# Adaptive-layernorm block on eight cores: FFN size-test tiles spread over the attention units, two FFN tiles in a free buffer, five output stores on two queues

### What does this kernel compute?

```python
# x: (8, 512, 512); per core one element (512, 512); 16 heads of 128, FFN width 1408
mod = (silu(c) @ wmod).reshape(8, 6, 1, 512)
sa, ca, ga, sb, cb, gb = (mod[:, i] for i in range(6))
ga, gb = sign(ga) * max(|ga|, 0.25), sign(gb) * max(|gb|, 0.25)
h = layernorm(x) * (1 + ca) + sa
q, k, v = split(h @ w_qkv)                         # 16 heads
probs = softmax(q @ k.T / sqrt(128))
values = einsum('bhqk,bhkd->bhkd', probs, v)       # column sums of probs times v
x = x + ga * (values @ w_o)
h = layernorm(x) * (1 + cb) + sb
W = lambda wq, s: (wq - 128) * s[:, None]          # int32 weights, a scale per row
x = x + gb * ((silu(h @ W(gate).T) * (h @ W(up).T)) @ W(down).T)
```

### Which lines change?

Three things are changed. (1) `wo_raw` has three buffers, and the size test's tiles are loaded one a unit from unit 2 on, each behind that unit's `wo` loads. (2) FFN tiles 4 and 5 are loaded for the FFN into `wqkv_raw` as soon as the last head's weights have been split; tiles 6 to 9 take the four buffers of `w_int` after tiles 0 to 3, and tile 10 the one of tile 4. (3) The output leaves as five stores, three from SyncE and two from ScalarE; the last tile is stored in two halves.

```diff
+SPARE = 2
+WO_RAW = 3
+SP_STORES, ACT_STORES = (0, 2, 4), (1, 3)
+FIRST_LOAD = 2
...
-        wo_raw = sb("wo_raw", [P, 2, D], f32)
+        wo_raw = sb("wo_raw", [P, WO_RAW, D], f32)
...
+        spare = wqkv_raw[:, :, :, :, :].rearrange("p b a k n -> p b (a k n)").bitcast(i32)
...
+        def ffn_raw(t):
+
+            slot = t if t < RAW + SPARE else t - RAW - SPARE
+            return raw[:, slot, :] if slot < RAW else spare[:, slot - RAW, :]
+
+        def wait_ffn_raw(engine, t):
+
+            if t < RAW:
+                engine.wait_ge(d_int[t], 16 * int_loads(t))
+            elif t < RAW + SPARE:
+                engine.wait_ge(d_spare[t - RAW], 16)
+            elif t < 2 * RAW + SPARE:
+                engine.wait_ge(d_int[t - RAW - SPARE], 16 * (int_loads(t - RAW - SPARE) + 1))
+            else:
+                engine.wait_ge(d_spare[t - 2 * RAW - SPARE], 32)
+
+        def store(engine, n):
+
+            t, cols = PIECES[n]
+            if n in POOL_ADDS:
+                engine.wait_ge(s_fin_pool, POOL_ADDS.index(n) + 1)
+            else:
+                engine.wait_ge(s_fin_dve, DVE_ADDS.index(n) + 1)
+            engine.dma_start(out_v[t, :, cols], res[:, t, cols]).then_inc(d_out[n], 16)
...
-            load_wo(0)
-            load_wo(1)
+            for h in range(WO_RAW):
+                load_wo(h)
...
-                if u == FIRST_CHECK - 1:
+                for h in WO_IN_UNIT.get(u, []):
+                    if h + WO_RAW < HEADS:
+                        sp.wait_ge(s_wolo, h + 1)
+                        load_wo(h + WO_RAW)
+                n = u - FIRST_LOAD
+                if n == 0:
                     sp.wait_ge(s_cols, KT)
                     sp.wait_ge(s_part, KT)
-                    for n in range(RAW):
-                        load_int(CHECKED[n])
-                n = u - FIRST_CHECK + RAW
                 if RAW <= n < HT:
                     sp.wait_ge(s_square, n - RAW + 1)
+                if 0 <= n < HT:
                     load_int(CHECKED[n])
-                for h in WO_IN_UNIT.get(u, []):
-                    if h + 2 < HEADS:
-                        sp.wait_ge(s_wolo, h + 1)
-                        load_wo(h + 2)
-            for t in range(RAW, HT):
-                sp.wait_ge(s_guhi, 2 * (t - RAW + 1))
-                sp.wait_ge(s_dhi, t - RAW + 1)
-                sp.wait_ge(s_gulo, 2 * (t - RAW + 1))
-                sp.wait_ge(s_dlo, t - RAW + 1)
-                load_int(t)
-            for t in range(ST):
...
-                sp.dma_start(out_v[t, :, :], res[:, t, :]).then_inc(d_out[t], 16)
...
+            sp.wait_ge(s_wqklo, 2 * HEADS)
+            sp.wait_ge(s_wvlo, HEADS)
+            for t in range(RAW, RAW + SPARE):
+                sp.dma_start(ffn_raw(t), wffn[t, :, :]).then_inc(d_spare[t - RAW], 16)
+            for t in range(RAW + SPARE, HT):
+                before = t - RAW - SPARE
+                sp.wait_ge(s_guhi, 2 * (before + 1))
+                sp.wait_ge(s_dhi, before + 1)
+                sp.wait_ge(s_gulo, 2 * (before + 1))
+                sp.wait_ge(s_dlo, before + 1)
+                if before < RAW:
+                    sp.dma_start(ffn_raw(t), wffn[t, :, :]).then_inc(d_int[before], 16)
+                else:
+                    sp.dma_start(ffn_raw(t), wffn[t, :, :]).then_inc(d_spare[before - RAW], 16)
+            for n in SP_STORES:
+                store(sp, n)
...
             def gate_up_weights(t):
-                act.wait_ge(d_int[t % RAW], 16 * int_loads(t))
+                wait_ffn_raw(act, t)
...
                     gate_up_weights(t + AHEAD - 1)
+            for n in ACT_STORES:
+                store(act, n)
```

More of the change, by code:

```diff
@@ L148, in adaln_block @@
         d_w0 = [sem(f"d_w0_{a}") for a in "qkv"]
-        d_wo = [sem(f"d_wo{i}") for i in range(2)]
+        d_wo = [sem(f"d_wo{i}") for i in range(WO_RAW)]
         d_int = [sem(f"d_int{i}") for i in range(RAW)]
-        d_out = [sem(f"d_out{t}") for t in range(ST)]
+        d_spare = [sem(f"d_spare{i}") for i in range(SPARE)]
+        d_out = [sem(f"d_out{n}") for n in range(len(PIECES))]
         s_const, s_ones, s_cs = sem("s_const"), sem("s_ones"), sem("s_cs")
@@ L186, in int_loads @@
         def int_loads(tile):
-            checked = sum(1 for t in CHECKED if t % RAW == tile % RAW)
-            return checked + (0 if tile < RAW else tile // RAW)
+            return sum(1 for t in CHECKED if t % RAW == tile % RAW)
+        def ffn_raw(t):
[17 more added lines that the diff above has]
+            engine.dma_start(out_v[t, :, cols], res[:, t, cols]).then_inc(d_out[n], 16)
         def e_done(group):
@@ L243, in load_wo @@
             def load_wo(h):
-                sp.dma_start(wo_raw[:, h % 2, :], wo[h * DH:(h + 1) * DH, :]).then_inc(d_wo[h % 2], 16)
+                sp.dma_start(wo_raw[:, h % WO_RAW, :], wo[h * DH:(h + 1) * DH, :]).then_inc(d_wo[h % WO_RAW], 16)
             def load_int(tile):
@@ L302, in _ @@
-            for t in range(ST):
[L303 to L307, removed]
-                sp.dma_start(out_v[t, :, :], res[:, t, :]).then_inc(d_out[t], 16)
-            for t in range(ST):
-                sp.wait_ge(d_out[t], 16)
+            sp.wait_ge(s_wqklo, 2 * HEADS)
@@ L312, in _ @@
+            for n in SP_STORES:
+                store(sp, n)
+            for n in range(len(PIECES)):
+                sp.wait_ge(d_out[n], 16)
         @block.gpsimd
@@ L340, in gate_wo @@
                 pool.wait_ge(s_rowdone, 1)
-                pool.wait_ge(d_wo[h % 2], 16 * (h // 2 + 1))
-                pool.tensor_tensor(wo_raw[:, h % 2, :], wo_raw[:, h % 2, :], gates[:, GATE_A, :], ALU.mult).then_inc(s_wogate, 1)
+                pool.wait_ge(d_wo[h % WO_RAW], 16 * (h // WO_RAW + 1))
+                pool.tensor_tensor(wo_raw[:, h % WO_RAW, :], wo_raw[:, h % WO_RAW, :], gates[:, GATE_A, :], ALU.mult).then_inc(s_wogate, 1)
             def split_wo(h):
                 pool.wait_ge(s_wohi, h + 1)
-                pool.tensor_tensor(wo_hl[:, h % SLOTS, LO, :], wo_raw[:, h % 2, :], as_f32(wo_hl[:, h % SLOTS, HI, :]),
+                pool.tensor_tensor(wo_hl[:, h % SLOTS, LO, :], wo_raw[:, h % WO_RAW, :], as_f32(wo_hl[:, h % SLOTS, HI, :]),
                                    ALU.subtract).then_inc(s_wolo, 1)
@@ L429, in wo_hi @@
                     act.wait_ge(s_e, e_done(h // GROUP - 2))
-                act.activation(wo_hl[:, h % SLOTS, HI, :], wo_raw[:, h % 2, :], ACT.Copy).then_inc(s_wohi, 1)
+                act.activation(wo_hl[:, h % SLOTS, HI, :], wo_raw[:, h % WO_RAW, :], ACT.Copy).then_inc(s_wohi, 1)
             def q_hi(h):
@@ L499, in gate_up_weights @@
                 if t % AHEAD < 2:
-                    act.activation(w_hl[:, t % AHEAD, HI, 0:2 * D], raw[:, t % RAW, 0:2 * D], ACT.Copy,
+                    act.activation(w_hl[:, t % AHEAD, HI, 0:2 * D], ffn_raw(t)[:, 0:2 * D], ACT.Copy,
                                    bias=-ZERO_POINT).then_inc(s_guhi, 2)
@@ L503, in gate_up_weights @@
                     for a in range(2):
-                        act.activation(ffn_weights(t, a, HI), raw[:, t % RAW, a * D:(a + 1) * D], ACT.Copy,
+                        act.activation(ffn_weights(t, a, HI), ffn_raw(t)[:, a * D:(a + 1) * D], ACT.Copy,
                                        bias=-ZERO_POINT).then_inc(s_guhi, 1)
@@ L511, in down_weights @@
                     act.wait_ge(s_sum, HEADS)
-                act.activation(ffn_weights(t, 2, HI), raw[:, t % RAW, 2 * D:3 * D], ACT.Copy,
+                act.activation(ffn_weights(t, 2, HI), ffn_raw(t)[:, 2 * D:3 * D], ACT.Copy,
                                bias=-ZERO_POINT).then_inc(s_dhi, 1)
@@ L827, in lo_part @@
             def lo_part(t, a):
-                return dve.scalar_tensor_tensor(ffn_weights(t, a, LO), raw[:, t % RAW, a * D:(a + 1) * D], -ZERO_POINT,
+                return dve.scalar_tensor_tensor(ffn_weights(t, a, LO), ffn_raw(t)[:, a * D:(a + 1) * D], -ZERO_POINT,
                                                 as_f32(ffn_weights(t, a, HI)), ALU.add, ALU.subtract)
```

### What does the profiler show before the change?

How to read it: one execution, slowest core, us unless ns; L and a number is a source line. 1 busy time by engine, 2 the same in 40 slices (tenths; PEclk the granted TensorE clock), 3 DMA queues, 4 the chain that set the end, 5 groups by cost and what they waited for, 6 DMA issues and landing times.

```text
span 329.0 us, 4196 instructions; the slowest of 8 cores (320.5 to 329.0 us)
## 1 busy us (share of the span) xinstructions
PE 317.4 (96%) x1454; PEld 267.1 (81%) x1454; DVE 212.9 (65%) x363; ACT 176.2 (54%) x335; POOL 150.6 (46%) x130
## 2 busy tenths in 40 slices
PE   7899999999979999999999999999999998999994
PEld 7898888888858888888888888888877897888883
DVE  2769878776755677388885638475686964633335
ACT  3143584677356856464785765756692432635210
POOL 1335364999278565564767467561920110000003
PEclk9658889999999988999999999999999999999999
DMA  6996442156949516451534520201000008543003
GB/s 173 306 302 199 109 127 67 64 126 166 295 153 312 206 55 176 176 194 32 191 111 146 182 76 0 65 0 34 0 0 3 0 0 231 182 163 99 0 1 132
DMA packets 12551, 39.90 MB, mean 121 GB/s; under 512 B 1776, under 2 KB 1776, under 8 KB 12016
## 3 DMA queue, kind: packets, MB, share of 16 engines
q1 hardware_dynamic: 12528, 39.60, 39.0%
HBM read 38.55 MB, written 1.05 MB: 120 GB/s over the span
## 4 chain that ended last, share of the span: by engine, by line
PE 76%; DMA 8%; POOL 6%; DVE 3%; issue 2%; ACT 2%; SPq 1%; DVEq 0%; POOLq 0%; ACTq 0%
PE bank L885 67%; DMA wo_raw<-wo 4%; POOL w_hl L325 3%; DMA w_int<-wffn 2%; DMA w_int<-wmod_cols 2%; POOL wo_raw L342 2%; PE bank L958 2%; PE bank L1009 2%; PE bank L901 2%; PE bank L1105 1%; DVE prob_sum L657 1%; POOL wo_hl L346 1%; POOL sum_hl L386 1%; SPq L247 1%; PE bank L992 1%
## 5 line engine op out<-in xcount | busy, mean ns | idle before, releaser
L885 PE MATMUL bank<-hT_hl,w_hl 128*128 128x512 f32 (+1 forms) x676 | 157.4, 389 | 1.5 <-ACT w_hl L500 1.5
L885 PEld LDWEIGHTS bank<-hT_hl,w_hl 128*128 128x128 f32 x676 | 126.7, 193 | 27.0 <-ACT w_hl L500 1.8
L325 POOL TENSOR_TENSOR w_hl<-wqkv_raw,w_hl 128x512 fp32r<-128x512 f32 x48 | 62.3, 1312 | 39.6 <-ACT w_hl L416 35.4
L885 PE MATMUL bank<-wo_hl,v_hl 128*128 128x512 f32 x208 | 50.5, 393 | 0.0
L641 DVE TENSOR_REDUCE neg_max<-bank 128x1 f32<-128x512 f32 x64 | 43.7, 691 | 8.6 <-PE bank L885 8.0
L885 PE MATMUL bank<-k_hl,q_hl 128*128 128x512 f32 x192 | 47.0, 394 | 0.0
L445 ACT ACTIVATE bank<-bank,neg_max 128x512 f32<-128x512 f32 x60 | 39.6, 660 | 12.8 <-DVE neg_max L641 12.8
L885 PEld LDWEIGHTS bank<-wo_hl,v_hl 128*128 128x128 f32 x208 | 39.3, 190 | 8.1
L885 PEld LDWEIGHTS bank<-k_hl,q_hl 128*128 128x128 f32 x192 | 36.8, 192 | 7.6
L657 DVE SCALAR_TENSOR_TENSOR prob_sum<-bank,inv_sum,prob_sum 128x512 f32<-128x512 f32 x45 | 33.7, 748 | 1.1
L351 POOL TENSOR_TENSOR v_hl<-v_sum,v_hl 128x512 fp32r<-128x512 f32 x15 | 19.5, 1298 | 27.0 <-ACT v_hl L464 26.9
(11 more groups left out here) (118 smaller groups left out, 387.1 us busy)
## 6 DMA issues: line engine op xcount, KB each, us to landing
w_int<-wffn SPq DMA_DIRECT2D x18, 768.0 KB, 7.0
wqkv_raw<-wqkv SPq DMA_DIRECT2D x15, 512.0 KB, 4.7
wqkv_raw<-wqkv SPq DMA_DIRECT2D x18, 256.0 KB, 3.1
wo_raw<-wo SPq DMA_DIRECT2D x16, 256.0 KB, 5.7
hF<-wmod_rows SPq DMA_DIRECT2D x3, 1024.0 KB, 7.8
w_int<-wmod_cols SPq DMA_DIRECT2D x4, 512.0 KB, 9.7
res<-x SPq DMA_DIRECT2D x4, 256.0 KB, 4.8
w_int<-wmod_rows SPq DMA_DIRECT2D x1, 1024.0 KB, 15.8
```

The costliest lines, as they stand in the source:

```text
L325: return pool.tensor_tensor(w_hl[:, h % 2, LO, cols], wqkv_raw[:, h % 2, a, :, :].rearrange("p k n -> p (k n)"), as_f32(w_hl[:, h % 2, HI, ...
L885: ins = pe.matmul(out_, lhsT_hl(left), rhs_hl(right), start=start and n == 0, stop=stop and n == len(passes) - 1)
```

### How long did it take before?

| | |
|---|---|
| time, median of 3 runs | 328.69 us (328.59 to 328.7) |
| profiled execution, its own time | 330.87 us |
| its span, slowest core (core 3) | 329.0 us |
| spans of the eight cores | 320.5 to 329.0 us |
| mean granted TensorE clock of the cores | 0.955 (core 3) to 0.985 (core 4) |
| busy on core 3 | PE 317.4, DVE 212.9, ACT 176.2, POOL 150.6 us |
| read from HBM | 38.55 MB, 120 GB/s over the span |

### What happened to the run time?

Run time went down by 1.6%.

The kernel takes 323.31 us (median of 4 executions; three of them lie between 323.1 and 323.49, the fourth, 364.37 us, had one die at a much lower clock and is left out of the ratio) against 328.65 us before. The ratio is 0.9837 with a 95% interval of 0.982 to 0.9854: 5.3 us less.

A forecast was written before the change was run, and what follows sets the result against it. TensorE was taken to bound the kernel nearly throughout, busy 317.4 of 329.0 us. Savings of 1.92 + 1.85 + 0.3 = 4.1 us gave 324.6, and a sixth of the possible extra made it 324.3 us, range 322.0 to 326.2.

The forecast's parts named there:

- the first term: TensorE's pause at 96.65 us, waiting for GpSimd's low part of the sums, would go whole: 1.92 us.
- the third: Tail after the last add: half the bytes on a shorter queue may save 0.3 us of 2.7 us.
- The wait for the sums: TensorE at 96.65 us, GpSimd late because wo queued behind four tile loads: 1.92 us would go whole.
- The wait for FFN tile 4 and the gaps behind it: TensorE at 278.84 us: 1.55 us waiting for weights, and some 0.3 us of small gaps, would go.
- The stores: Last store, 2.7 us from last add to end: a smaller one on a shorter queue may save 0.3 us.
- The possible extra: After the wait, 60 products took 15.05 us against 13.60, clock below full: about 2 us, a sixth counted.
- The way to the slower side: Loads in units 2 to 5 delay head weights, GpSimd some 5 us late: about 330 us; slower given 0.04.

### Why was the prediction right?

The time, 323.3 us, lies in the range of 322.0 to 326.2, and 1.0 us under the 324.3 us forecast. The main cause of the gain is the one that the prediction put first: the output projection's weights no longer wait in SyncE's queue behind four FFN tiles, 3 MB, so GpSimd does not stand up to 9.5 us for them, the low part of the sums is there in time, and TensorE does not pause near 95 us. With the three buffers and the spread tiles alone the kernel took 326.25 us beside 329.78 (ratio 0.9907, some 3.1 us), out of a ratio of 0.9853 for the whole change on the same chip. On another chip those two alone gave no gain (332.75 beside 330.03 us): the pause was gone there too, but the granted clock, averaged over the eight cores, was 0.955 to 0.963 instead of 0.964 to 0.974. No run of the whole change is known to be from that chip.

That the sum came so close is partly luck: the first term was too small, the third came to nothing, and the errors offset each other in part. Term by term:

- **The wait for the sums, counted as 1.92 us: right in kind, too small.** The 1.92 us were read from one core. Before, six cores waited 1.1 to 2.7 us, and two of those with more than 2 us then ran at half clock (0.51) for about 3 us: on core 6 two units took 33.0 us, with a wait of 2.1, and 29.1 us after the change. The term measures about 3.1 us (2.1 to 4.0) instead of 1.9.
- **The wait for FFN tile 4 and the gaps behind it, counted as 1.85 us: right.** Core 3, the profiled one, had the longest such wait; its stretch from the last sums to the end fell from 82.3 us to 80.3, by 2.0. The other five cores that waited needed 81.4 to 81.9 us, 1.1 to 1.4 more than after. With the early tile loads alone the kernel took 328.49 us, ratio 0.9964, some 1.2 us less; added to the three buffers and spread tiles, on another chip, they took it from 326.25 to 324.45 us, 1.8 us less.
- **The stores, counted as 0.3 us: not borne out.** From the last addition to the end it was 2.7 us before and 2.8 after on the slowest cores. The whole change with the old stores took 324.45 us, with the new ones 324.93. A store of half the bytes still takes 2.3 us to land where a whole one of the old kernel takes 2.7. The Trainium skill, "DMA: Bandwidth & Descriptors", Anatomy of one DMA, gives each transfer of the GpSimd path a constant part of about 2.0 us beside its bytes; these come from SyncE and ScalarE, and their two landing times agree with it: 0.4 us more for twice the bytes leaves about 1.9 us for the constant part, an estimate.
- **The possible extra, 2 us of lower clock behind the wait, counted at a sixth: the link was wrong.** The prediction took the stretch of 15.05 us for 60 products, 112 to 127 us on core 3, for an aftermath of the wait. That clock was 0.81, not the half clock that follows a pause. Only cores 2 and 3 had it there; cores 0, 4, 5 and 6 had waited too and kept full clock. And it comes without a pause: in the profile of before all eight cores had it somewhere between 34 and 52 us, ahead of the wait, and with only the wo buffers and the size-test loads changed, and TensorE never idle, cores 2 and 3 had it three more times between 72 and 147 us. On another chip that same kernel was profiled without any of it and was 0.9% faster than the kernel before. What does hang on the wait is the half clock right behind it.
- **The way to the slower side, head weights held up by the tile loads in units 2 to 5: did not come.** TensorE waits for head weights on no core of the changed kernel, and its units from 57 to 108 us take 11.3, 11.3, 14.1 and 15.0 us on every core.

So the sum of 4.1 us came to 5.3 when first measured and to about 4.8 when measured again: 3.1 for the wait with its half clock and 1.2 to 1.8 for tile 4, which were predicted as 1.9 and 1.85, nothing for the stores, and the rest within the intervals. Why two of the cores with a wait of over 2 us fell to half clock and a third, with 2.4 us, did not, stays open.

### What carries over to other kernels?

A long load that nothing needs soon should not stand ahead of a short load that gates the next step, in one in-order queue; one more buffer for the short load, issued a unit earlier, was enough here to end the wait. Price a pause of TensorE by what it does to the stretch behind it as well, and on all cores, not by the wait of the profiled one alone. For a tail that ends in a store, splitting it gained nothing that could be measured here, where half the bytes take 2.3 us to land and all of them 2.7. And look at the granted clock on more than one chip: the third buffer and the spread tile loads alone gave 0.9% on one and nothing on another.

### What did the runs show of the hardware beyond that?

The granted clock was also held at 0.81, between its two levels of 1.2 and 2.4 GHz. With all cores busy it is 1.00 most of the time, falls to 0.50 during the start (10 to 28 us) and behind some pauses, and in some executions is held at 0.81 for some 4 to 15 us at a time while TensorE never idles. Two windows of the kernel before, core 3:

```profile
117.00:120.00 3.00, 3.00 (x14) 0.81 0.29 75
120.00:123.00 3.00, 3.00 (x13) 0.81 0.03 12
```

In the profile of the kernel with only the wo buffers and size-test loads changed this came in pairs: cores 0 and 1 together, 2 and 3 together, 4 and 5 for a shorter time, 6 and 7 not at all. The Trainium skill, "TensorE: Matmul & The Clock Gate", Part 1, Seeing it yourself, has a level of 13/16 as a limit on current that takes a whole die and is held while the load lasts. The level agrees with the 0.81; but here it came and went while all eight cores were busy, pair by pair, and in four profiled executions it did not come at all: that of the kernel after, and those of three changed kernels that were run together on one chip.

It decides how a profile is to be read: the profiled execution of before was held at 0.81 for some 30 us in all on its slowest core, and the three units that it touched behind 46 us took 11.9, 15.5 and 15.7 us where they take 11.1, 14.1 and 15.0 after. These 2.9 us of the 7.7 between the two profiles are not shown to belong to the change.
